# Routing and the writes of rows to slots, turn by turn inside the second linear product

## The chip, the cores and the metric
The kernel runs on one core of one Trainium2 chip. The metric is the time of one execution on the device, in microseconds, lower is better. Engines are named as in the profile: PE is TensorE's matmul, PEld its weight load, DVE is VectorE, ACT is ScalarE, POOL is GpSimd, SP is SyncE, whose queue issues most transfers.

## The reference
One graph layer and one mixture-of-experts layer over 6250 rows of 256 values, with 200,000 edges:

```python
xn = layernorm(x)
msg_sum = segment_sum(xn[src], dst); deg = segment_sum(1, dst)
agg = msg_sum / maximum(deg, 1)
f = gelu(agg @ W_l.T + b_l + xn @ W_r.T)
f = (f - mean(f)) * rsqrt(var(f) + 1e-5) * ln_gamma + ln_beta
x1 = x + f + xn
h = layernorm(x1)
probs = softmax(h @ gate_w + gate_b)          # 8 experts
idx, prb = argmax(probs), max(probs)
pos = running count of rows that chose the same expert, in row order
kept = pos < C                                 # C = 977 slots an expert
buf[idx, pos] = h for the kept rows
y = relu(buf @ w1 + b1) @ w2 + b2
out = x1 + nan_to_num(y[idx, pos] * prb * kept)
```

## The kernel before
The rows lie in 49 tiles of 128 partitions (the last has 106 rows); a group is 8 tiles, the seventh group is one tile. The kernel is one block with a program for each engine, and the order of the work is the order in which these programs are written; engines wait for each other at semaphores.

The stages are these. Up to about 888 us, rows are normalized, `xn @ W_r` is made and put away in `res_table`, the sums `x + xn + beta` in `rows_table`, and the messages are aggregated (28 tiles by counting matrices, 21 by gathered rows, L769) into `sums`. Then comes the stage that matters here, over the groups. SP loads a group of both tables back (L625, L626) and waits for it before it issues the next one. For each group:

- `linear2`: ACT makes the means (L1126), PE transposes them (L816 into `pT`), ACT copies them out (L1137), PE multiplies with W_l (L952) and adds the loaded `resid` through an identity product (L954), ACT takes the Gelu (L1141). PE waits for the group's load before its first transposes.
- `group2` on VectorE: moments of the Gelu (L1228, L1231), an rsqrt by a shift, a guess and three Newton steps (L1206 to L1219), the normalization with gamma (L1507), the sum into `rows` (L1511), moments and rsqrt of that sum, two copies of them into `rows` (L1516, L1517), and eight normalized tiles (L1519).
- `gate2`: PE transposes these tiles (L816 into `pH`), ACT copies them (L1148), PE multiplies with the gate weights (L969), and ACT copies the group's logits (L1150).

PE and ACT run it staggered: `linear2` of group 0, then for each g `linear2` of g + 1 and `gate2` of g, as hardware loops over pairs of groups with the last ones written out.

After all groups VectorE does the routing over all 49 x 8 logits at once: bias, largest, first of the largest (`picked`), the sum of the Exp that ACT takes (L1157), a scan of the tiles' counts, which PE makes with two products with a triangle and with ones (L978, L979), and from these the slot of each row. When all slots are found, POOL writes 49 tiles of rows with an indirect transfer each:

```python
pool.wait_ge(slots_ready, 2)
for t in range(NT):
    nc.gpsimd.indirect_dma_start(slot_table, ...slot_ix[0:n, t:t + 1]..., rows[0:n, t, :], ...)
```

SP issues the weights of the first two experts when the slots are found (L645 to L647), and the experts' rows (L653, L656) when all 49 writes have landed. Then a loop over the 8 experts follows, two at a time, with rows normalized (L1601), transposed, two linear products (L1001, L1014) and an indirect write of the result (L802).

Of the kernel before, what the change touches and what calls it, by code (L numbers as in the profile page):

```python
# [7 lines left out]
I32 = mybir.dt.int32  # L8
# [5 lines left out]
P = 128  # L14
# [14 lines left out]
PAIRS = (NT - 1) // (2 * G)  # L29
assert NT == PAIRS * 2 * G + 1  # L30
GROUPS = [(t0, min(G, NT - t0)) for t0 in range(0, NT, G)]
HALF = 4

TOK_TILES = -(-CAP // P)
# [113 lines left out]
STEPS = steps()  # L148
DENSE_DONE = {t: s for s, (_, t, dense, _) in enumerate(STEPS) if NT - 1 in dense}
# [5 lines left out]
GENERAL_STEP = next(k for k, b in enumerate(BATCHES) if b[0] == 6)  # L155
GENERAL_BLOCK = sum(len(s[3]) for s in STEPS[:GENERAL_STEP]) + 2
# [52 lines left out]


def groups(eng, body, own=None, per=0):

    with eng.Fori(0, PAIRS) as i:
        if own:
            own.enter(i, per)
        for b in range(2):
            body(i * (2 * G) + b * G, G, b, i * 2 + b)
    if own:
        own.leave(PAIRS)
    body(NT - 1, 1, 0, 2 * PAIRS)  # L220


def staggered(eng, ahead, body, own=None, per=0):

    ahead(0, G, 0, 0)
    with eng.Fori(0, PAIRS - 1) as i:
        if own:
            own.enter(i, per)
        for b in range(2):
            ahead(i * (2 * G) + (b + 1) * G, G, 1 - b, i * 2 + b + 1)  # L230
            body(i * (2 * G) + b * G, G, b, i * 2 + b)
    if own:
        own.leave(PAIRS - 1)
    t0, g = (PAIRS - 1) * 2 * G, 2 * (PAIRS - 1)
    for b in range(2):
        ahead(t0 + (b + 1) * G, G if b == 0 else 1, 1 - b, g + b + 1)
        body(t0 + b * G, G, b, g + b)
    body(NT - 1, 1, 0, 2 * PAIRS)
# [16 lines left out]
def gnn_moe(nc, x, src, dst, w_l, b_l, w_r, gamma, beta, gate_w, gate_b, w1, b1, w2, b2, out):  # L255
    ctx = ExitStack()
    with ctx:
# [87 lines left out]
        upper = sb("upper", [P, P])  # L345
        ones = sb("ones", [P, P])
        lane = sb("lane", [P, P])
# [20 lines left out]
        x2T = gath_flat[:, 0:2 * D].rearrange("p (b d) -> p b d", b=2)  # L368
# [9 lines left out]
        routing = sb("routing", [P, NT * X + 6 * NT])  # L378
        logits = routing[:, 0:NT * X].rearrange("p (t e) -> p t e", e=X)
        dst_ix = routing[:, 0:GATHER_COLS].bitcast(I32)  # L380
        small = routing[:, NT * X:].rearrange("p (k t) -> p k t", k=6)
# [30 lines left out]
        n8 = NT * X  # L412

        def route(k):
            return stage_flat[:, k * n8:(k + 1) * n8].rearrange(
                "p (t e) -> p t e", e=X)

        picked, score, descend, before, place = (route(k) for k in range(5))
        notfirst = route(5).rearrange("p t e -> p (t e)").rearrange("p (e t) -> p e t", e=X)
# [9 lines left out]
        b2_sb = [res[:, o + b * D:o + (b + 1) * D] for b in range(2)]  # L429
        o += 2 * D  # L430
# [44 lines left out]
        w_l_in, back, group_back = sem("w_l_in"), sem("back"), sem("group_back")  # L475

        sums_ready, mean_ready, xT_ps2, xT_sb2, f_ps, g_sb, x1_ready, x1_stored, x2_ready, gT_ps, gT_sb, gate_ps, gate_sb = (
            sem(s) for s in ("sums_ready", "mean_ready", "xT_ps2", "xT_sb2", "f_ps", "g_sb", "x1_ready", "x1_stored",
                             "x2_ready", "gT_ps", "gT_sb", "gate_ps", "gate_sb"))

        shifted, exped, picked_ready, counts_ps, slots_ready, dispatched = (sem(s) for s in (
            "shifted", "exped", "picked_ready", "counts_ps", "slots_ready", "dispatched"))
# [29 lines left out]
        def _(sp):  # L512
# [107 lines left out]

            sp.wait_ge(tile_summed, T)

            def load_back(t0, nt, b, g):
                at = bass.ds(t0, nt) if nt > 1 else slice(t0, t0 + 1)
                sp.dma_start(resid[:, at, :], res_table[:, at, :]).then_inc(back, 16)  # L625
                sp.dma_start(rows[:, at, 0:D], rows_table[:, at, :]).then_inc(back, 16)  # L626
                sp.wait_ge(back, g * 32 + 32)
                sp.sem_inc(group_back, 1)

            groups(sp, load_back)  # L630


            def store_x1(t0, nt, b, g):
                sp.wait_ge(x1_ready, g + 1)
                if nt == G:
                    sp.dma_start(out[bass.ds(t0 * P, G * P), :].rearrange("(t p) d -> p t d", p=P),
                                 rows[:, bass.ds(t0, G), 0:D]).then_inc(x1_stored, 16)
                else:
                    sp.dma_start(out[t0 * P:N, :], rows[0:LAST, t0, 0:D]).then_inc(x1_stored, 16)

            groups(sp, store_x1)

# [16 lines left out]
            sp.wait_ge(slots_ready, 2)  # L659
            for b in range(2):  # L660
                load_weights(b, b)
# [11 lines left out]
            sp.wait_ge(x1_stored, 16 * (2 * PAIRS + 1))  # L673
# [6 lines left out]
        def _(pool):  # L680
# [25 lines left out]
            own(nc.gpsimd.memset(ones[:, :], 1.0))  # L706
            own(nc.gpsimd.memset(ident[:, :], 0.0))
# [4 lines left out]
            nc.gpsimd.affine_select(out=upper[:, :], in_=ones[:, :], compare_op=ALU.is_ge, fill=0.0, base=0,  # L712
# [71 lines left out]
            pool.wait_ge(slots_ready, 2)  # L784
            pool.wait_ge(table_filled, 32)
            for t in range(NT):
                n = P if t < NT - 1 else LAST
                nc.gpsimd.indirect_dma_start(  # L788
                    slot_table, bass.IndirectOffsetOnAxis(ap=slot_ix[0:n, t:t + 1], axis=0), rows[0:n, t, :], None,
                    bounds_check=X * CAP - 1, oob_is_err=False).then_inc(dispatched, 16)  # L790


            pool.wait_ge(x1_stored, 16 * (2 * PAIRS + 1))
# [18 lines left out]
        def _(pe):  # L812
# [126 lines left out]
            def linear2(t0, nt, b, g):  # L939

                pe.wait_ge(group_back, g + 1)
                for j in range(nt + 1):
                    if j < nt:
                        pe.wait_ge(xT_sb2, t0 + j + 1)
                        pe.wait_ge(mean_ready, t0 + j + 1)
                        transpose_rows(pT[j % 2], stage[:, b, j, 0:D], P, xT_ps2)
                    if j > 0:
                        pe.wait_ge(xT_sb2, t0 + j + 2)
                        pe.wait_ge(g_sb, t0 + j)
                        c = (j - 1) % 2  # L950
                        for k in range(DK):
                            nc.tensor.matmul(pR[c][:, 0:D], xT[:, c, k * P:(k + 1) * P], w_l_sb[:, k, :],  # L952
                                             start=(k == 0), stop=False)
                        nc.tensor.matmul(pR[c][:, 0:D], ident[:, :],  # L954
                                         resid[:, bass.ds(t0 + j - 1, 1), :].rearrange("p a d -> p (a d)"),
                                         start=False, stop=True).then_inc(f_ps, 1)

            def gate2(t0, nt, b, g):
                for j in range(nt + 1):
                    if j < nt:  # L960
                        pe.wait_ge(x2_ready, t0 + j + 1)
                        pe.wait_ge(gT_sb, t0 + j + 1)
                        transpose_rows(pH[j % 2], stage[:, b, j, 0:D], P, gT_ps)
                    if j > 0:
                        pe.wait_ge(gT_sb, t0 + j + 2)
                        if j == 1:
                            pe.wait_ge(gate_sb, g + 1)
# [693 lines left out]
```

## Time and profile before

| | us |
|---|---|
| median of 3 runs (1617.61 to 1619.24) | 1618.65 |
| the profiled execution's own time | 1619.05 |
| its span, first to last instruction | 1617.2 |
| PE busy | 1265.1 (78%) |
| DVE busy | 996.6 (62%) |
| ACT busy | 474.3 (29%) |
| POOL busy | 744.8 (46%) |
| mean granted clock of TensorE | 0.905 |

A row of a timeline has the start, the length, the engine, the line and the operation with its output and input; `x8` merges eight in a row. In square brackets stand the idle time ahead of it on that engine and the one that ended it. The granted clock is a share of the full 2.4 GHz; 0.50 is the 1.2 GHz level.

### The profile page before, as it was taken

To read this page: it belongs to the slowest core of one execution; us is meant where nothing else is said; L and a number is where in the kernel's file an instruction comes from. 1 tells how busy PE (TensorE), PEld (TensorE's weight loads), DVE (VectorE), ACT (ScalarE), POOL (GpSimd) and SP (SyncE) were. 2 spreads that over 40 slices of the span, in tenths; PEclk is the share of its full clock that TensorE was granted. 3 is DMA by queue.
4 is the path that set the end of the run, shared out by engine and by line. 5 is a ranking of instruction groups with operands and counts; after the bars stand their busy time and mean duration, and the time that the engine had idled before them with its cause. 6 is when DMAs were issued, how large, how long until landed. Compare 5 with 4: busy or idle time off the path is not lost.

```text
span 1617.2 us, 24298 instructions
## 1 busy us (share of the span) xinstructions
PE 1265.1 (78%) x8473; PEld 1010.5 (62%) x8473; DVE 996.6 (62%) x2292; ACT 474.3 (29%) x1037; POOL 744.8 (46%) x656
## 2 busy tenths in 40 slices
PE   0125556999599998999999689730599999999995
PEld 0114444899499987888888578620276677567654
DVE  3786189998477776767664488840153564357436
ACT  0335451233133333333332444310222212321220
POOL 8145877887777787777770000027111121121112
PEclk9967779999799999999999868655699999999998
DMA  4535449223333333333330731033202202220200
GB/s 135 200 141 210 154 134 276 78 82 91 93 95 89 89 89 90 92 95 90 95 95 21 257 112 53 27 140 124 63 16 85 90 25 93 81 101 27 93 3 8
DMA packets 99973, 159.02 MB, mean 98 GB/s; under 512 B 19757, under 2 KB 77351, under 8 KB 99089
## 3 DMA queue, kind: packets, MB, share of 16 engines
q1 hardware_dynamic: 71300, 88.02, 16.3%
q0 software_dynamic: 27088, 68.62, 14.2%
q10 hardware_dynamic: 1472, 0.96, 0.2%
q8 instruction: 60, 0.98, 0.2%
q14 instruction: 53, 0.43, 0.1%
HBM read 106.26 MB, written 54.73 MB: 100 GB/s over the span
## 4 chain that ended last, share of the span: by engine, by line
PE 37%; POOL 32%; DVE 11%; issue 11%; SPq 4%; DMA 3%; ACT 1%; DVEq 0%; POOLq 0%; ACTq 0%
POOL gath L769 26%; PE pH L1001 13%; PE pR L1014 12%; DVE rows L1384 3%; POOL slot_table L788 2%; SPq L548 2%; PE pR L952 2%; PE pR L835 2%; PE pT L816 2%; POOL gath L702 1%; PE pR L877 1%; PE pR L878 1%; PE pG L969 1%; PE pR L954 1%; DVE bn L1228 1%
## 5 line engine op out<-in xcount | busy, mean ns | idle before, releaser
L769 POOL DMA_INDIRECT gath<-xn_table,stage x422 | 497.9, 1180 | 131.5 <-issue 128.2
L877 PE MATMUL pR<-res,rows 128*128 128x257 f16 x1372 | 312.8, 273 | 0.7 <-DVE sums L1435 0.7
L878 PE MATMUL pR<-res,rows 128*128 128x256 f16 x1372 | 312.8, 272 | 0.0
L1384 DVE TENSOR_TENSOR rows<-key,rows 128x1568 f16<-128x1568 f16 (+1 forms) x275 | 265.0, 964 | 0.0
L802 POOL DMA_INDIRECT out_rows<-res,stage x64 | 70.9, 1107 | 397.6 <-DVE res L1628 352.7
L1384 DVE TENSOR_TENSOR rows<-lane,rows 128x1024 f16<-128x1024 f16 (+1 forms) x275 | 188.0, 684 | 6.7 <-PE pT L862 4.7
L1102 ACT ACTIVATE rows<-pH 128x392 f16<-128x392 f32 x223 | 101.1, 495 | 251.6 <-PE pH L862 251.5
L788 POOL DMA_INDIRECT slot_table<-rows,slot_ix x49 | 48.9, 998 | 241.9 <-DVEq L1590 227.3
L1102 ACT ACTIVATE rows<-pT 128x392 f16<-128x392 f32 x224 | 102.0, 498 | 182.5 <-PE pT L862 181.1
L877 PEld LDWEIGHTS pR<-res,rows 128*128 128x128 f16 x1372 | 133.2, 97 | 16.4 <-issue 1.1
L878 PEld LDWEIGHTS pR<-res,rows 128*128 128x128 f16 x1372 | 133.6, 97 | 13.8
L862 PE MATMUL pH<-rows 128*128 128x196 f16 x1125 | 122.3, 250 | 20.0 <-DVE rows L1384 19.7
L835 PE MATMUL pR<-sums,xT 128*128 128x256 f32 x196 | 61.5, 450 | 94.3 <-ACT xT L1074 94.3
L1184 ACT ACTIVATE sums<-pH,b_now 128x465 f32<-128x465 f32 (+1 forms) x128 | 85.5, 668 | 153.2 <-PE pH L1001 153.2
L1601 DVE TENSOR_SCALAR res<-stage 128x256 f32<-128x256 f32 x64 | 21.6, 407 | 168.3 <-DMA stage<-slot_table 168.1
L862 PE MATMUL pT<-rows 128*128 128x196 f16 x1069 | 114.9, 248 | 9.6 <-DVE rows L1384 9.5
L862 PEld LDWEIGHTS pH<-rows 128*128 128x128 f16 x1125 | 97.7, 98 | 30.7 <-DVE rows L1384 24.2
L1014 PE MATMUL pR<-gath,sums 128*128 128x256 f32 (+1 forms) x512 | 115.7, 379 | 0.0
L1014 PE MATMUL pR<-res,sums 128*128 128x256 f32 (+1 forms) x512 | 114.7, 379 | 0.0
L1001 PE MATMUL pH<-sums,gath 128*128 128x512 f32 (+1 forms) x256 | 107.9, 583 | 0.6 <-ACT sums L1168 0.6
L1001 PE MATMUL pH<-sums,res 128*128 128x512 f32 (+1 forms) x256 | 105.5, 572 | 0.0
L835 PEld LDWEIGHTS pR<-sums,xT 128*128 128x128 f32 x196 | 40.9, 229 | 101.1 <-ACT xT L1074 96.6
(204 smaller groups left out, 1984.3 us busy)
## 6 DMA issues: line engine op xcount, KB each, us to landing
gath<-in_L_ffn_w SPq DMA_DIRECT2D x8, 1024.0 KB, 6.4
res<-in_L_ffn_w SPq DMA_DIRECT2D x8, 1024.0 KB, 7.5
slot_table<-fill SPq DMA_DIRECT2D x1, 7930.0 KB
stage<-slot_table SPq DMA_DIRECT2D x8, 910.0 KB
gath<-xn_table,stage POOLq DMA_INDIRECT x422, 2.9
code_table<-sums SPq DMA_DIRECT2D x8, 781.2 KB
rows<-in_x SPq DMA_DIRECT2D x6, 1024.0 KB, 9.7
xn_table<-res SPq DMA_DIRECT2D x6, 1024.0 KB
```

What stands on the lines that cost most here:

```text
L769: nc.gpsimd.indirect_dma_start(gath[:, (j % SLOTS) * COLS + k % COLS, 0:2 * D], None, xn_table, bass.IndirectOffsetOnAxis(ap=src_ix[:, k:k ...
L788: nc.gpsimd.indirect_dma_start(slot_table, bass.IndirectOffsetOnAxis(ap=slot_ix[0:n, t:t + 1], axis=0), rows[0:n, t, :], None, bounds_chec ...
L802: nc.gpsimd.indirect_dma_start(out, bass.IndirectOffsetOnAxis(ap=slot_rows[b][0:n, m, TOKEN:TOKEN + 1].bitcast(I32), axis=0), final[c][0:n ...
L835: done = nc.tensor.matmul(pR[c][:, 0:D], xT[:, c, k * P:(k + 1) * P], w_r_sb[:, k, :], start=(k == 0), stop=(k == DK - 1))
L862: done = nc.tensor.matmul(pC[g % COUNT_BANKS][:, half * GW:(half + 1) * GW], hot[:, slot, 0:P], hot[:, slot, P:HOT], start=first, stop=last)
L877: nc.tensor.matmul(pD[:, 0:CNT], of, pieces[:, h, D:D + CNT], start=first, stop=False)
L878: done = nc.tensor.matmul(pD[:, 0:D], of, pieces[:, h, 0:D], start=False, stop=last)
L1001: done = nc.tensor.matmul(pH[u % 2][:, 0:cn], w1_sb[b][:, k, f * P:(f + 1) * P], inT[:, k, c0:c0 + cn], start=(k == 0), stop=(k == DK - 1))
L1014: done = nc.tensor.matmul(pR[m % 2][0:n, 0:D], hidden[:, f, m * P:m * P + n], w2_sb[b][:, f, :], start=(f == 0), stop=(f == FK - 1))
L1102: nc.scalar.activation(at, of, ACT.Copy, scale=1.0 / COUNT_SCALE).then_inc(counts_taken, 1)
L1184: nc.scalar.activation(hidden[:, f, c0:c0 + cn], pH[u % 2][:, 0:cn], ACT.Relu, bias=b1_now[:, b, f:f + 1]).then_inc(hid_sb, 1)
L1384: done = nc.vector.tensor_tensor(v.rearrange("p n (a b) -> p n a b", b=4), like[:, :].rearrange("p (a b) -> p a b", b=4).unsqueeze(1).to_b ...
```

## The change
The second linear stage is written out without loops, in seven turns (six of 8 tiles, one of one), and the routing and the writes of a turn are made inside it.

- SP issues all 14 loads back at once, each turn with its own semaphore, then the weights of expert 0; after that the store of each turn's x1, and after the third of them the weights of expert 1. PE waits for a turn's load only before the first identity product of the turn.
- The degrees of all tiles but the last dense one and those after it are found one tile early, W_l and gamma are loaded during the aggregation.
- `group2` becomes `sum2` and `norm2`. The rsqrt has one operation less and writes straight into `rows`. VectorE normalizes the even tiles of a turn, ACT the odd ones.
- VectorE takes the logits from PSUM itself. `pick2` and `slot2` do the routing for 8 tiles. The count of earlier rows is made by PE in `place2`: in half-width numbers, a triangle product, one with the running counts (`carry`), and one with ones for each earlier tile, all added in PSUM.
- VectorE's order is `sum2(g)`, `pick2(g-1)`, `norm2(g)`, `slot2(g-1)`; PE's is `linear2(g+1)`, `place2(g-1)`, `gate2(g)`; ACT's is `linear2(g+1)`, the Exp of g-1, `gate2(g)`.
- POOL writes the eight tiles of a turn when its slots are found. The token numbers are copied into `rows` by POOL.

```diff
+TURN_TILES = [8, 8, 8, 8, 8, 8, 1]
+TURNS = [(sum(TURN_TILES[:g]), n) for g, n in enumerate(TURN_TILES)]
...
-            groups(sp, load_back)
+            for g, (t0, nt) in enumerate(TURNS):
+                sp.dma_start(resid[:, t0:t0 + nt, :], res_table[:, t0:t0 + nt, :]).then_inc(group_back[g], 16)
+                sp.dma_start(rows[:, t0:t0 + nt, 0:D], rows_table[:, t0:t0 + nt, :]).then_inc(group_back[g], 16)
...
-            pool.wait_ge(slots_ready, 2)
             pool.wait_ge(table_filled, 32)
-            for t in range(NT):
+            for g, (t0, nt) in enumerate(TURNS):
+                pool.wait_ge(slots_ready, g + 1)
+                for t in range(t0, t0 + nt):
...
+            def place2(g):
+
+                t0, nt = TURNS[g]
+                pe.wait_ge(picked_ready, g + 1)
+                if g > 0:
+                    pe.wait_ge(place_taken, g)
+                done = nc.tensor.matmul(pS[:, 0:nt * X], upper16[:, :], picked[:, g % 2, 0:nt, :], start=True,
+                                        stop=(nt == 1 and g == 0))
+                if g > 0:
+                    done = nc.tensor.matmul(pS[:, 0:nt * X], ones16[:, :],
+                                     carry[:, g % 2, :].unsqueeze(1).to_broadcast([P, nt, X]), start=False, stop=(nt == 1))
+                for s in range(1, nt):
+                    done = nc.tensor.matmul(pS[:, s * X:nt * X], ones16[:, :], picked[:, g % 2, 0:nt - s, :],
+                                            start=False, stop=(s == nt - 1))
+                done.then_inc(place_ps, 1)
+
+            linear2(0)
+            for g in range(len(TURNS)):
+                if g + 1 < len(TURNS):
+                    linear2(g + 1)
+                if g > 0:
+                    place2(g - 1)
+                gate2(g)
+            place2(len(TURNS) - 1)
...
+            def gate2(g):
+                t0, nt = TURNS[g]
+                act.wait_ge(norm2_found, g + 1)
+                for j in range(1, nt, 2):
+                    nc.scalar.activation(stage[:, g % 2, j, 0:D], rows[:, t0 + j, 0:D], ACT.Identity,
+                                         bias=rows[:, t0 + j, NMR:NMR + 1], scale=rows[:, t0 + j, RSTD:RSTD + 1]
+                                         ).then_inc(x2_odd, 1)
                 for j in range(nt):
                     act.wait_ge(gT_ps, t0 + j + 1)
                     act.wait_ge(gate_ps, t0 + j + 1)
                     nc.scalar.copy(x2T[:, j % 2, :], pH[j % 2][:, 0:D]).then_inc(gT_sb, 1)
...
+            def share2(g):
+                nt = TURNS[g][1]
+                act.wait_ge(shifted, g + 1)
+                v = shares[:, g % 2, 0:nt, :]
+                nc.scalar.activation(v, v, ACT.Exp).then_inc(exped, 1)
...
+            for g in range(len(TURNS)):
+                sum2(g)
+                if g > 0:
+                    pick2(g - 1)
+                norm2(g)
+                if g > 0:
+                    slot2(g - 1)
+            pick2(len(TURNS) - 1)
+            slot2(len(TURNS) - 1)
```

`pick2` has nine small operations (logits and bias, largest, difference, equal, times, largest, equal, sum over tiles, running count), `slot2` eight (sum of the shares, count times picked, reciprocal, sum, over, and three to the slot), on 8 to 64 elements a partition.

## Rows read from the trace of the kernel before

**Rows 1.** The page's chain that ended last, by line.
```profile
POOL gath L769 26%; PE pH L1001 13%; PE pR L1014 12%; DVE rows L1384 3%; POOL slot_table L788 2%; SPq L548 2%; PE pR L952 2%; PE pR L835 2%; PE pT L816 2%; POOL gath L702 1%; PE pR L877 1%; PE pR L878 1%; PE pG L969 1%; PE pR L954 1%; DVE bn L1228 1%
```
**Rows 2.** Busy time by stretch; the clock is the last but two.
```profile
888.00:1065.00 177.00, 142.31 (x686) 121.41 (x686) 132.02 (x546) 74.32 (x205) 0.00 (x0) 0.74 0.32 110
1065.00:1078.00 13.00, 2.98 (x4) 1.18 (x4) 10.31 (x25) 0.53 (x2) 0.00 (x0) 0.63 0.00 0
1078.00:1144.40 66.40, 0.00 (x0) 0.00 (x0) 0.00 (x0) 0.00 (x0) 48.90 (x49) 0.50 0.43 151
```
**Rows 3.** Timeline of PE: a turn's gate part, and a later one's first row.
```profile
982.43 0.60 PE L816 MATMUL pH<-ident,stage 128*128 128x128 f32 x4
...
987.09 0.67 PE L816 MATMUL pH<-ident,stage 128*128 128x128 f32 x2
988.26 0.67 PE L816 MATMUL pH<-ident,stage 128*128 128x128 f32 x2
...
991.37 1.09 PE L816 MATMUL pT<-ident,stage 128*128 128x128 f32 x4 [0.93 <-ACT stage L1126]
...
1030.06 0.60 PE L816 MATMUL pH<-ident,stage 128*128 128x128 f32 x4
```
**Rows 4.** Timeline of ACT in the same turn.
```profile
982.80 0.38 ACT L1141 ACTIVATE res<-pR 128x256 f32 x1 [0.92 <-PE pR L954]
...
995.88 0.37 ACT L1137 COPY xT<-pT 128x256 f32<-128x256 f32 x1 [2.37 <-PE pT L816]
```
**Rows 5.** Busy time in stretches of 4 us of that turn.
```profile
984.00:988.00 4.00, 4.00 (x31) 3.84 (x31) 3.65 (x21) 1.70 (x5) 0.00 (x0) 0.79 0.57 194
988.00:992.00 4.00, 3.07 (x15) 2.89 (x16) 3.73 (x15) 1.60 (x5) 0.00 (x0) 0.50 0.00 0
```
**Rows 6.** Timeline of VectorE in that turn.
```profile
983.44 2.71 DVE L1228 BATCH_NORM_STATS2 bn<-res 128x6 f32 x8 [1.48 <-ACT res L1141]
...
989.38 0.17 DVE L1219 SCALAR_TENSOR_TENSOR nmr<-mv,rs 128x8 f32<-128x8 f32 x1
...
996.39 2.71 DVE L1228 BATCH_NORM_STATS2 bn<-rows 128x6 f32 x8
...
1002.86 2.67 DVE L1519 TENSOR_SCALAR stage<-rows,rs,nmr 128x256 f32 x8
```
**Rows 7.** Timeline of ACT: eight normalized tiles, and the two later table loads.
```profile
47.08 4.04 ACT L1044 ACTIVATE gath<-rows,nmr,rs 128x256 f32<-128x256 f32 x8
...
900.73 1.28 ACT L1141 ACT_TABLE_LOAD   x1
902.03 0.38 ACT L1141 ACTIVATE res<-pR 128x256 f32<-128x256 f32 x1
...
1063.72 1.28 ACT L1157 ACT_TABLE_LOAD   x1
```
**Rows 8.** Timeline at the head of the stage, PE and VectorE.
```profile
895.83 1.09 PE L816 MATMUL pT<-ident,stage 128*128 128x128 f32 x4 [8.07 <-SPq L628]
...
898.82 1.06 PE L954 MATMUL pR<-res,ident 128*128 128x256 f32 x2
...
912.21 2.71 DVE L1228 BATCH_NORM_STATS2 bn<-res 128x6 f32 x8 [22.96 <-ACT res L1141]
```
**Rows 9.** Timeline of VectorE: the one-tile group, and one routing operation.
```profile
1057.44 0.43 DVE L1228 BATCH_NORM_STATS2 bn<-rows 128x6 f32<-128x256 f32 x1
...
1060.87 0.40 DVE L1519 TENSOR_SCALAR stage<-rows,rs,nmr 128x256 f32<-128x256 f32 x1
...
1064.81 0.56 DVE L1536 TENSOR_REDUCE routing<-routing 128x49 f32<-128x392 f32 x1
```
**Rows 10.** Timeline of POOL and SP: first and last of 49 writes, first read.
```profile
1078.35 1.02 POOL L788 DMA_INDIRECT slot_table<-rows,slot_ix  x1 [227.27 <-DVEq L1590]
...
1140.29 1.60 POOL L788 DMA_INDIRECT slot_table<-rows,slot_ix  x1 [0.30 <-issue]
1144.38 0.37 SPq L653 DMA_DIRECT2D stage<-slot_table  x1
```

More of the change, by code:

```diff
@@ L208, in leave @@
         self.n, self.off = self.start + self.per * trips, None
[L211 to L238, printed above, removed]
 class Range:
@@ L411, in gnn_moe @@
         assert o <= (NT + 1) * CNT, o
[L412 to L419, printed above, removed]
+        o = DK * F + FK * D
+        x2T = gath_flat[:, o:o + 2 * D].rearrange("p (b d) -> p b d", b=2)
+        o += 2 * D
+        b2_sb = [gath_flat[:, o + b * D:o + (b + 1) * D] for b in range(2)]
+        o += 2 * D
+        logits, score, place = (gath_flat[:, o + k * G * X:o + (k + 1) * G * X].rearrange("p (t e) -> p t e", e=X)
+                                for k in range(3))
+        o += 3 * G * X
+        shares = gath_flat[:, o:o + 2 * G * X].rearrange("p (b t e) -> p b t e", b=2, e=X)
+        o += 2 * G * X
+        picked = gath_flat[:, o:o + G * X].bitcast(F16).rearrange("p (b t e) -> p b t e", b=2, e=X)
+        o += G * X
+        carry = gath_flat[:, o:o + X].bitcast(F16).rearrange("p (b e) -> p b e", b=2)
+        o += X
+        turned = gath_flat[:, o:o + X]
+        o += X
+        largest, total, where, over, keep = (gath_flat[:, o + k * G:o + (k + 1) * G] for k in range(5))
+        o += 5 * G
+        best = gath_flat[:, o:o + 2 * G].rearrange("p (b t) -> p b t", b=2)
+        o += 2 * G
+        assert o <= SLOTS * COLS * GROW // 2
         slot_ix = sb("slot_ix", [P, NT], I32)
@@ L1515, in group2 @@
-                rsqrt(nt)
-                own(nc.vector.tensor_copy(rows[:, bass.ds(t0, nt), RSTD], rs[:, 0:nt]))
-                own(nc.vector.tensor_copy(rows[:, bass.ds(t0, nt), NMR], nmr[:, 0:nt]))
-                for j in range(nt):
-                    nc.vector.tensor_scalar(stage[:, b, j, 0:D], tile_rows(t0 + j), rs[:, j:j + 1], nmr[:, j:j + 1],
-                                            ALU.mult, ALU.add).then_inc(x2_ready, 1)
-                nc.vector.engine_nop().then_inc(x1_ready, 1)
@@ L1582, in _, with norm2 @@
-            own(nc.vector.tensor_tensor(keep, keep, over, ALU.add))
-            own.wait()
-            nc.vector.tensor_copy(slot_ix[:, :], keep).then_inc(slots_ready, 1)
+                nc.vector.engine_nop().then_inc(x1_ready, 1)
+            def norm2(g):
+                t0, nt = TURNS[g]
+                moments([rows[:, t0 + j, 0:D] for j in range(nt)])
+                rsqrt(nt, rows[:, t0:t0 + nt, RSTD], rows[:, t0:t0 + nt, NMR])
+                nc.vector.engine_nop().then_inc(norm2_found, 1)
+                for j in range(0, nt, 2):
+                    nc.vector.tensor_scalar(stage[:, g % 2, j, 0:D], rows[:, t0 + j, 0:D], rows[:, t0 + j, RSTD:RSTD + 1],
+                                            rows[:, t0 + j, NMR:NMR + 1], ALU.mult, ALU.add).then_inc(x2_even, 1)
```

312 lines of the change are left out of this document (160 added, 152 removed).

## The prediction, made before the change was run
> **What bounds the kernel now.** I read the chain that ended last first: the reader is to see that the gathers, the expert products and the row writes `slot_table L788` carry it, and that L788 stands on it at all [rows 1]. Then the busy time by stretch: after the aggregation come 177 us of the second linear stage, 13 us of routing and 66.4 us in which only POOL works, on 49 row writes [rows 2]. These writes go 1.29 us apart ((1140.29 - 1078.35) / 48), and the experts' rows are asked for 4.09 us after the last one starts [rows 10]. So everything from 1065 to 1144.38 is serial, and it is what the change puts inside the stage before it.
>
> In that stage a full turn takes 23.8 us (two from 982.43 to 1030.06) [rows 3]. From the gate transposes to the next linear transposes it is 8.94 us, the other 14.9 are `linear2`. TensorE's granted clock is at half its full level (0.50, the 1.2 GHz level) at the end of the gate part; a gate tile there costs 1.17 us (987.09 to 988.26), 0.46 of it before the product [rows 3, 5]. VectorE works 22.1 us a turn, from 983.44 to the end of the last normalized tile, and has waited 1.48 us for the last Gelu before it [rows 6]. So PE with ACT sets the turn, and VectorE is just behind.
>
> **Part by part.** I write L for the moment when PE goes from a `linear2` to what follows (982.43 in the turn shown).
>
> *The head.* PE now waits for the first load at the first identity product, not at the first transposes: 898.82 - 895.83 = 3.0 us earlier [rows 8]. The degrees, the first means and W_l come sooner, but they are there before that load either way. SP issues all 14 loads at once; the first pair still leads the queue, so I give this nothing. Each rsqrt loses one operation of 0.2 us with its gap and the two copies go: 0.7 us from the start of `sum2` to the end of the rsqrt of `norm2` [rows 6]. The first normalization is found at 912.21 - 3.0 + (1002.86 - 983.44) - 0.7 = 927.9.
>
> *The gate part.* ACT makes the four odd tiles before its first copy: 4.04 / 8 = 0.5 us each, 2.0 together [rows 7]. From turn 1 on Exp and Gelu alternate. Each of them has a table load of 1.28 us ahead of its first use now, so I charge a load at each change of function; Copy between them shows none [rows 7]. In a turn the last Gelu ends at L + 0.75 [rows 4]; then load 1.28, Exp 0.2, odd tiles 2.0, copy and handover 0.5: the first gate product is at L + 4.7. PE has done its nine small count products meanwhile (half-width data; some 1 us, at most 2). By then the clock is down (mean 0.79 over 984 to 988, 0.50 after) [rows 5]. Eight products of 0.71 and six pairs of transposes of 0.46 make 8.4: the part ends at L + 13.1, not L + 8.94. `linear2` follows at once, because ACT no longer copies the logits. Its Gelu load falls where ACT idles 2.37 us before its third copy [rows 4]; I charge 0.3. The turn is 13.1 + 14.9 + 0.3 = 28.3 us, 4.5 more than now.
>
> The Trainium skill, "ScalarE: Activation LUTs", section "What ACT_TABLE_LOAD costs", has a switch of sets at about 2.66 us, 1.38 of it a drain, and advises doing all work of one set before the other, which this change undoes. By its figure the time would be an estimated 1580. Here the Gelu starts 0.02 us after its load ends, so the trace shows the load and no drain [rows 7].
>
> *VectorE.* Removed a turn: four of eight row normalizations (1.3) and the 0.7 above. Added: nine operations of `pick2` and eight of `slot2`, on up to 64 elements. The bounds are 0.17 us (8 elements) and 0.56 (392 elements); the size is nearest the first, so I take 0.26 with the gap [rows 6, 9]: 17 x 0.26 = 4.4. That gives 22.1 - 2.0 + 4.4 = 24.5, under 28.3: hidden. At the upper bound (0.6 with the gap) the turn would be 30.3, 2.0 more. If PE got faster, VectorE would be late next, at 24.5.
>
> *The writes.* Eight take 10.3 us on POOL, hidden in 28.3. The stores of x1 and the weights of the first experts still end before the writes do; nobody waits for them. POOL's token copy has most of the stage to itself.
>
> *Positions.* Turn 0 has neither load: 927.9 + 2.5 + 8.4 + 14.9 = 953.7 is the third L, 28.3 more the fourth, 982.0, where it is 982.43 now. Two turns of 4.5 more: the sixth L comes at 1030.06 - 0.4 + 9.0 = 1038.7.
>
> *The tail, from the sixth L.* Count products and `slot2` of the turn before, 2.9; `sum2`, 12.8; `pick2`, 2.3: 18.0. First part of `norm2`, 5.9: 23.9 [rows 6]. Gate part of this turn, 2.5 + 8.4: 34.8. VectorE has done the one-tile `sum2` by then and takes `pick2` (2.6 with the wait), the one-tile `norm2` (1060.87 - 1057.44 with its even tile, less what goes: 3.5) and `slot2` (2.0): 42.9 [rows 9]. POOL starts 1.0 later. Eight writes of 1.29, and the forty-ninth starts at 54.2, its own slot long found. Plus 4.09: 58.3 [rows 10]. The experts' rows are asked for at 1038.7 + 58.3 = 1097.0, not 1144.38: 47.4 us earlier.
>
> *The experts.* Nothing in their loop moves. They begin at the low clock now and would again, since PE still stands idle before them.
>
> **Sum.** The profiled execution took 1619.05 us (span 1617.2 and 1.85 around it), 0.4 above the median of the runs, 1618.65. 1619.05 - 47.4 = 1571.7, against the median 1571.3. I say 1572.
>
> **Rivals.**
> - *The clock or the changes of function are kinder* (0.14). For it: the full level held through 4 us of gate work. Against it: it fell in the turn shown, and a longer pause will hardly hold it [rows 5]. Without loads a turn would lose 1.6, three turns 5: 1567. Without the fall a gate part would cost 4 less (five of them on the path) and `linear2` some 2.6 less (its first tiles run at the low level, and 5 of its 14.9 us are spent there; in four): 1542.
> - *ACT stands idle behind each load* (0.08). If it paused as long again as the load of 1.28 us, at Exp and at Gelu, three turns would be 2.6 longer: 1580. Against it: the Gelu that follows its load at once. The Trainium skill's page named above has this pause as its rule.
> - *Longer turns* (0.23). PE may stay at the low level through `linear2`, since the change lengthens the pause before it: a tile would cost twice what it does at the other, four linear parts on the path would be 10 longer each: 1612. Part of it, or small operations at their upper bound (3 x 2.0 and 4 in the tail: 1582), or writes that slow while VectorE works, give values between. Against it: the level rose after the pause of this turn too.
> - *Turns that no longer overlap* (0.04), the other side. `slot2` of a turn waits for count products that are queued on PE behind the next `linear2`, and the next `sum2` is queued behind that `slot2`. If this closed to a ring, a turn were the sum: `linear2` 15.2, counts 1, `slot2` 2, `sum2` 12.8, `pick2` 2.3, `norm2` 5.9, gate 10.9: 50 us, and three of them 65 more than in the forecast: 1637. It decides from a turn of 28.3 + 47.4 / 3 = 44 us. Against it: each `linear2` needs only the sums, a stage buffer used two turns before, and PE.
> - *The time does not move* (0.02): slots are found turn by turn, but the first write waits for something at the stage's end.
>
> **Numbers.** The forecast has 0.49, and its own range is 1560 to 1585 (loads free, to small operations at their upper bound). The range over all cases, with no more than 2 in 10 left out, is 1554 to 1596. Within 0.2% is about what a measurement of this kernel can't tell from no change. Faster 0.94, the same 0.02, slower 0.04.
>
> **What the profile of the changed kernel would show.** Turns of about 28 us between the first gate transposes; from turn 1 on a table load before each Exp, from turn 2 on one at each first Gelu, with ACT at work until L + 4.3; VectorE waiting for the last Gelu or for PE's counts; 49 writes in six bursts of eight and one single, the last nine alone after the stage; the first read of slot rows at about 1097. Turns near 24 would show ACT's additions hidden, turns over 31 the clock or VectorE; a gap between a load and its function would show the pause; writes over 1.4 us apart would show that POOL and VectorE disturb each other.

## The result, and the profile after

The changed kernel takes 1572.66 us (median of 4 runs, 1569.07 to 1573.08) against 1618.95 for the kernel before beside it: a ratio of 0.9707, 95% interval 0.9687 to 0.9726. The profiled execution took 1572.88 us, its span is 1571.1. The forecast was 1572.

Where the 46 us went is seen at one place, the end of the writes. POOL and SP in the timeline of the changed kernel, the sixth turn's burst, the forty-ninth write and the first read of the experts' rows:

```profile
1083.75 0.98 POOL L782 DMA_INDIRECT slot_table<-rows,slot_ix  x1 [5.74 <-DVE slot_ix L1604]
...
1094.06 1.60 POOL L782 DMA_INDIRECT slot_table<-rows,slot_ix  x1 [0.30 <-issue]
1098.12 0.39 SPq L629 DMA_DIRECT2D stage<-slot_table  x1
```

The read stood at 1144.38 before [rows 10], so it comes 46.3 us earlier. Behind it nothing moved: 1572.88 - 1098.12 = 474.8 us to the end, 1619.05 - 1144.38 = 474.7 before. The writes are as many as they were; forty of them now have their slots by 1067, and only nine are left for the end, 1.29 us apart as before. Under the turns they go a little slower: the second burst takes 9.55 us from its first start to its eighth (989.40 to 998.95, 1.36 each), with single gaps of up to 1.59 us. The prediction had named over 1.4 us as the sign that POOL and VectorE disturb each other; what causes these gaps wasn't looked into, and they are hidden.

What a turn looks like, first PE (L, as in the prediction, is the moment when PE goes from a `linear2` to what follows; here 985.12). The rows are those between one `linear2` and the next, with the first gate product at 989.54:

```profile
985.12 0.19 PE L979 MATMUL pS<-gath,upper 128*128 128x64 f16 x1
985.15 0.19 PE L982 MATMUL pS<-gath,ones 128*128 128x64 f16 x1
985.18 0.32 PE L985 MATMUL pS<-gath,ones 128*128 128x56 f16 x7
985.36 0.42 PE L810 MATMUL pH<-ident,stage 128*128 128x128 f32 x2
987.82 0.44 PE L810 MATMUL pH<-ident,stage 128*128 128x128 f32 x2 [2.04 <-ACT stage L1164]
989.54 0.61 PE L969 MATMUL pG<-gate_w_sb,gath 128*128 128x8 f32 x4 [1.29 <-ACT gath L1170]
...
995.26 0.67 PE L810 MATMUL pH<-ident,stage 128*128 128x128 f32 x2
995.72 1.72 PE L969 MATMUL pG<-gate_w_sb,gath 128*128 128x8 f32 x8
997.29 1.09 PE L810 MATMUL pT<-ident,stage 128*128 128x128 f32 x4
...
1003.80 1.10 PE L947 MATMUL pR<-w_l_gamma,xT 128*128 128x256 f32 x4 [0.73 <-ACT res L1158]
...
1012.52 0.19 PE L979 MATMUL pS<-gath,upper 128*128 128x64 f16 x1
```

The nine count products take 0.24 us together (985.12 to 985.36). PE then waits twice, 2.04 us for the first odd tile and 1.29 for the first copy, and once more, 0.73, for the first Gelu of the next `linear2`. ACT in the same turn says why:

```profile
985.32 0.38 ACT L1158 ACTIVATE res<-pR 128x256 f32<-128x256 f32 x1 [0.91 <-PE pR L951]
985.72 1.28 ACT L1176 ACT_TABLE_LOAD   x1
987.02 0.26 ACT L1176 ACTIVATE gath<-gath 128x64 f32<-128x64 f32 x1
987.18 2.06 ACT L1164 ACTIVATE stage<-rows 128x256 f32<-128x256 f32 x4
989.14 0.61 ACT L1170 COPY gath<-pH 128x256 f32<-128x256 f32 x2
```

Last Gelu, table load, Exp, four odd tiles, copy, without a gap anywhere: the chain of the prediction, L + 4.42 where it had L + 4.7. The Exp starts 0.02 us after its load ends, as the Gelu did in [rows 7]. VectorE waits for this Exp too, with an idle time of 3.9 to 5.0 us in each of four turns:

```profile
987.30 0.22 DVE L1590 TENSOR_REDUCE gath<-gath 128x8 f32<-128x64 f32 x1 [5.00 <-ACT gath L1176]
1014.71 0.22 DVE L1590 TENSOR_REDUCE gath<-gath 128x8 f32<-128x64 f32 x1 [3.90 <-ACT gath L1176]
```

The granted clock (last but two) in stretches of 2 us. It is whole until 991, through both waits and up to the third gate product, then at the 1.2 GHz level until 1001, which takes in the first tile of the next `linear2`:

```profile
989.00:991.00 2.00, 1.46 (x13) 1.38 (x13) 2.00 (x7) 1.13 (x4) 1.29 (x2) 0.99 0.04 15
991.00:993.00 2.00, 2.00 (x12) 2.00 (x12) 1.68 (x14) 0.74 (x2) 1.66 (x2) 0.50 0.33 119
...
999.00:1001.00 2.00, 2.00 (x6) 1.56 (x5) 2.00 (x6) 0.44 (x2) 0.95 (x1) 0.50 0.37 133
1001.00:1003.00 2.00, 2.00 (x11) 1.48 (x9) 1.75 (x9) 1.40 (x2) 0.00 (x0) 0.95 0.45 159
```

A gate tile costs 0.62 us at the full level and 1.17 at the half; a turn was 28.53 us (L 956.59 to 985.12), then twice 27.4 (to 1039.89).

### The profile page after: what moved, and what is told of

It is laid out like the page before. It is cut to its first block, busy times and chain, and to the rows that moved or that the text cites. A ratio compares the mean times of both kernels' runs of the same rounds, so it can differ in the third digit from the quotient of the medians.

```text
span 1571.1 us, 23825 instructions
## 1 busy us (share of the span) xinstructions
PE 1270.7 (81%) x8524; PEld 1016.8 (65%) x8524; DVE 1003.2 (64%) x2331; ACT 495.7 (32%) x1068; POOL 750.0 (48%) x658
## 4 chain that ended last, share of the span: by engine, by line
PE 40%; POOL 31%; issue 9%; DVE 9%; SPq 4%; DMA 4%; ACT 3%; POOLq 0%; DVEq 0%; ACTq 0%
POOL gath L758 27%; PE pH L1018 14%; PE pR L1031 13%; DVE rows L1403 3%; PE pR L947 2%; SPq L541 2%; PE pR L829 2%; PE pT L810 2%; PE pG L969 2%; POOL gath L690 2%; PE pR L951 1%; PE pR L871 1%; PE pR L872 1%; PE pH L810 1%; DMA load_table<-starts 1%
## 5 line engine op out<-in xcount | busy, mean ns | idle before, releaser
L1403 DVE TENSOR_TENSOR rows<-lane,rows 128x1024 f16<-128x1024 f16 (+1 forms) x275 | 188.9, 687 | 10.2 <-PE pT L856 8.1
L1653 DVE COPY_PREDICATED res<-res 128x256 f32<-128x256 int32 x192 | 86.0, 448 | 28.8 <-DVE res L1653 9.5
```

The source lines that it names most:

```text
L1403: done = nc.vector.tensor_tensor(v.rearrange("p n (a b) -> p n a b", b=4), like[:, :].rearrange("p (a b) -> p a b", b=4).unsqueeze(1).to_b ...
L1653: own(nc.vector.copy_predicated(y, mask[k][0:n, :], v[0:n, :]))
```

## The experiments

The times of one kernel differ by some 10 us between runs of one set (1613.54 to 1623.91 for the kernel before), and the profiles show that much of it lies before the changed stage: the first rows reach PE at 894.9 in one profile and at 901.6 in another, with the same code ahead of them. So each experiment is read in its trace from that arrival on, and the time of the whole stands beside it. The columns are the arrival of the first rows, and from there on the third L, the sixth L and the first read of the experts' rows, each counted from the one before it; the third L to the sixth is three turns. (In the two rows with turns of 5 and 4 the sixth L comes early, because the third of these turns ends on a `linear2` of five tiles.)

```
                          arrival  to 3rd L  to 6th L  to read   sum    median   ratio to before, interval
changed kernel             898.63    57.96     83.30    58.23   199.49  1572.66  0.9707 (0.9687-0.9726)
changed kernel, again      901.57    59.26     84.03    58.24   201.53  1575.75  0.9726 (0.9701-0.9751)
late writes                897.43    59.52     84.06   113.73   257.31  1628.81  1.0052 (1.0033-1.0072)
no Exp                     900.17    59.31     76.31    56.82   192.44  1566.65  0.9668 (0.9634-0.9701)
odd tiles between copies   897.94    57.97     78.42    57.44   193.83  1566.05  0.9667 (0.9634-0.9699)
waits filled               894.94    57.68     75.92    58.26   191.86  1565.08  0.9679 (0.9645-0.9714)
waits and tiles filled     896.99    57.64     72.75    58.24   188.63  1560.19  0.9641 (0.9609-0.9673)
wait at transposes         898.58    60.29     82.90    58.26   201.45  1573.81  0.9723 (0.9682-0.9764)
VectorE normalizes all     899.18    58.04     75.59    57.10   190.73  1561.17  0.9644 (0.9612-0.9675)
turns of 5 and 4           898.97    58.08     78.79    57.64   194.51  1571.03  0.9714 (0.9680-0.9748)
all parts filled           898.35    53.45     73.32    58.84   185.61  1558.37  0.9623 (0.9592-0.9653)
filled, and 5 and 4        899.19    53.40     68.74    60.30   182.44  1556.68  0.9608 (0.9583-0.9633)
```

From the read to the end of the span every profile has 472 to 474 us, so what the sum loses, the time loses.

**The changed kernel again**, on the chip of the last two experiments.

> The changed kernel again, unaltered, on the chip of the two runs beside it. Every theory: 1569 to 1574 us, 199.5 us from the first identity product to the read of rows, turns of 28.5 and 27.4 us. What differs between its runs should lie ahead of the first identity product (the aggregation ended between 886.5 and 891.9 us in the profiles so far).

Its median, 1575.75, is 3 us above the first and above the range expected; its profiled execution is 4.7 longer (1577.60 for 1572.88). Of that 2.9 is the later arrival, as expected, but 2.0 us lie behind it (59.26 and 84.03 for 57.96 and 83.30), where nothing should have differed. Here the clock does: it rises 3.6 us after the arrival in one and 5.3 after it in the other. Windows of 2 us, first the changed kernel (arrival 898.63), then the same kernel again (arrival 901.57):

```profile
901.00:903.00 2.00, 2.00 (x9) 1.64 (x8) 0.00 (x0) 1.93 (x4) 0.00 (x0) 0.70 1.09 359
903.00:905.00 2.00, 2.00 (x12) 1.75 (x11) 0.00 (x0) 1.54 (x6) 0.00 (x0) 1.00 1.09 428
```
```profile
905.00:907.00 2.00, 2.00 (x7) 1.53 (x7) 0.00 (x0) 1.48 (x5) 0.00 (x0) 0.53 1.12 399
907.00:909.00 2.00, 2.00 (x12) 1.75 (x11) 0.00 (x0) 1.14 (x4) 0.00 (x0) 1.00 0.96 388
```

So differences of 2 us in the sum are within what one kernel shows, and below I only lean on larger ones.

**Late writes.** The routing stays in the turns, but POOL waits for all slots first.

```diff
-                pool.wait_ge(slots_ready, g + 1)
+                pool.wait_ge(slots_ready, len(TURNS))
```

> GpSimd waits for the slots of all 49 tiles before its first write; everything else stands as in the changed kernel, routing in turns included. Forecast's theory (the gain is that the writes lie under the turns): the slots of the last tile come at 1086.6 us as in the changed kernel's trace, then 49 writes 1.29 us apart, so the last one starts near 1149.5 and the read of rows near 1153.5 instead of 1098.1: a time near 1572.7 + 55.4 = 1628 us, slower than the kernel before (1619). Rival (interleaving the routing is itself the gain and the writes mostly ride along): a time under 1600. Rival (writes under the turns slow VectorE): the turns get shorter than 27.4 us once no write runs in them, and the time ends nearer to 1618.

The read comes at 1154.74 and the time is 1628.81, slower than before the change by 0.52% (0.33 to 0.72).

```profile
1088.70 1.03 POOL L782 DMA_INDIRECT slot_table<-rows,slot_ix  x1 [199.31 <-DVE slot_ix L1604]
1090.04 1.00 POOL L782 DMA_INDIRECT slot_table<-rows,slot_ix  x1 [0.30 <-issue]
```

The whole gain is the overlap of the writes. The rest of the change taken together, the earlier head and the routing in turns, costs 8 us net (1628.81 against 1620.73 for the kernel before beside it). The turns are no shorter without writes (84.06 against 83.30 and 84.03), and VectorE's 25 sums into `rows` (L1539) between 985 and 1086 take 481 ns each in both traces: the rival in which writes slow VectorE is out.

**No Exp.** A Copy takes the place of the Exp, so the probabilities are not the reference's.

```diff
-                nc.scalar.activation(v, v, ACT.Exp).then_inc(exped, 1)
+                nc.scalar.activation(v, v, ACT.Copy).then_inc(exped, 1)
```

> The Exp of the shares is replaced by a Copy, so the probabilities are not the reference's; no table load is left between the turns. Forecast's theory: a load costs its own 1.28 us and nothing behind it. Gone in each turn are 1.28 us ahead of the odd tiles and the 0.73 us that TensorE waited for the first Gelu: 2.0 us for each of four turns and 1.3 for the fifth, the read of rows 8 to 9 us earlier, time near 1564 (1562 to 1567). Rival (ScalarE idle behind each load): nothing idle can be gone that the trace did not show, but if idle time is hidden in the Exp or Gelu, 3.3 us or more a turn, time under 1560. Rival (loads are hidden under TensorE or VectorE, which wait for something else): within 1.5 us of 1572.7.

PE waits 0.61 us for the odd tile instead of 2.04 (PE, in its turn that begins at 984.38):

```profile
985.64 0.44 PE L810 MATMUL pH<-ident,stage 128*128 128x128 f32 x2 [0.61 <-ACT stage L1164]
987.37 0.95 PE L969 MATMUL pG<-gate_w_sb,gath 128*128 128x8 f32 x4 [1.29 <-ACT gath L1170]
```

That is 1.43 less, and the 0.73 ahead of the first Gelu is gone: 2.2 a turn from the waits, 2.3 to 2.6 measured (83.30 or 84.03, less 76.31, over 3), the sum 7 to 9 us less. A pause behind each load would have had to give 3.3 or more. So the load ahead of the Exp costs its own length on the path, the one ahead of the Gelu 0.73 of its 1.28 us, and neither shows a pause behind it.

**Odd tiles between copies.** ACT makes odd tile 1, then one odd tile after each of the first copies.

```diff
-                for j in range(1, nt, 2):
-                    nc.scalar.activation(stage[:, g % 2, j, 0:D], ..., ACT.Identity, ...).then_inc(x2_odd, 1)
+                odd(1)
                 for j in range(nt):
...
                     nc.scalar.copy(x2T[:, j % 2, :], pH[j % 2][:, 0:D]).then_inc(gT_sb, 1)
+                    odd(2 * j + 3)
```

> ScalarE normalizes odd tile 1, then copies the first transposes, and makes tiles 3, 5 and 7 between copies; no work is added or taken. Forecast's theory (the gate part waits for the four odd tiles before its first product, 2.06 us of ScalarE): the first gate product comes 1.5 us earlier in each of six gate parts, and the tiles behind it are set by TensorE (0.6 us at the full clock, 1.17 at the half), not by ScalarE's 0.4 + 0.5: 1.2 to 1.5 us a turn, time near 1565 (1563 to 1568). Rival (ScalarE then is late with tiles 3, 5, 7 or with the copies): the wait only moves, time within 2 us of 1572.7. Rival (less idle on TensorE lets the clock stay up longer, too): up to 3 us a turn, time 1556 to 1562.

The first gate product follows the transposes at once, with no wait of its own, 2.98 us after L (981.86) instead of 4.42:

```profile
984.56 0.44 PE L810 MATMUL pH<-ident,stage 128*128 128x128 f32 x2 [2.04 <-ACT stage L1166]
984.84 0.59 PE L969 MATMUL pG<-gate_w_sb,gath 128*128 128x8 f32 x4
```

Three turns are 4.9 us shorter (1.6 a turn), the sum 5.7, the time as expected. The four odd tiles ahead of the first copy are a real cost, but an avoidable one: it is their place, not their work.

**Waits filled.** In turns 1 to 4 PE computes products into a transposed buffer that nobody reads any more: four ahead of the second transposes, three ahead of the first gate product.

```diff
+            def pad(n, cols):
+                for _ in range(n):
+                    nc.tensor.matmul(pT[0][:, 0:cols], ident[:, :], w_l_sb[:, 0, 0:cols], start=True, stop=True)
...
                 for j in range(nt + 1):
+                    if j == 1 and g in range(1, 5):
+                        pad(4, D)
...
                     if j > 0:
+                        if g in range(1, 5):
+                            pad(*(3, D) if j == 1 else (0, 0))
```

> In turns 1 to 4 TensorE computes four products of 256 columns whose result nobody reads ahead of the second tile's transposes of a gate part, and three ahead of the first gate product, so that its waits of 2.04 and 1.29 us are filled; the output is unchanged. Clock theory (the granted clock falls from 1.00 to 0.50 about 5.5 us into each gate part because TensorE idled 3.3 us there, and it costs five tiles x 0.55 us and 1.9 us at the start of linear2): the clock stays at 1.00 longer, up to 4.6 us a turn less on TensorE, of which VectorE's 24.5 us of work a turn let through some 2.9: 4 turns x 2.9, time near 1561 (1559 to 1566). Rival (what lowers the clock is the gate part's narrow products themselves, idle or not): the fall stays where it is, and the fillers cost 0 to 0.5 us a turn, time 1572 to 1575.

The fillers take what had been waits; the first gate product stands at L + 4.43, as before. But the clock now stays whole through most of the gate part, falls at about 986.8 in its last tile and is low in the next `linear2` (windows of 4 us; L is 977.38, the gate part ends at 987.13):

```profile
981.00:985.00 4.00, 4.00 (x33) 3.41 (x31) 3.72 (x20) 2.44 (x8) 2.72 (x3) 1.00 0.18 67
985.00:989.00 4.00, 3.96 (x24) 3.30 (x24) 3.69 (x15) 2.78 (x9) 3.09 (x4) 0.72 0.28 100
989.00:993.00 4.00, 4.00 (x12) 3.18 (x11) 3.96 (x11) 1.61 (x3) 2.61 (x3) 0.50 0.25 89
993.00:997.00 4.00, 4.00 (x21) 3.34 (x21) 3.57 (x14) 3.21 (x9) 0.00 (x0) 0.93 0.69 243
```

Turns are 2.5 us shorter, a little under the 2.9 expected; the clock theory holds, except that the fall is put off and not avoided. In windows of 1 us it comes 10.2, 9.4 and 8.0 us after L in three turns, against 3.6, 5.8 and 5.7 in the changed kernel.

**Waits and tiles filled.** One more unread product of 128 columns in each gate tile but the first, so seven a turn (not eight, as I wrote below).

```diff
                         if g in range(1, 5):
-                            pad(*(3, D) if j == 1 else (0, 0))
+                            pad(*(3, D) if j == 1 else (1, 128))
```

> As the run with fillers, and one more unread product of 128 columns in each of the eight tiles of gate parts 1 to 4 (1.7 us of TensorE a turn at the full clock). With fillers alone the clock fell some 5 us later, in the first tiles of the second linear product. If it is the narrow gate products that let the clock fall, it now stays at 1.00 through the turn: 1.7 us dearer in the gate part, 2.7 to 3 us cheaper in the linear product, so a turn of 24.0 to 24.5 us (VectorE's own work is 23.5), first identity product to read of rows 188 to 191 us (191.9 with fillers alone, 199.5 in the changed kernel). If the clock falls whatever TensorE does there: turns of 27 us, 198 us or more, a time of about 1570.

Now the clock doesn't fall in the turn at all; two windows where it did, and VectorE's only idle time in the turn:

```profile
985.00:989.00 4.00, 4.00 (x40) 4.00 (x39) 3.41 (x23) 2.06 (x6) 3.08 (x4) 1.00 0.29 105
989.00:993.00 4.00, 3.79 (x23) 3.19 (x23) 3.96 (x11) 2.85 (x8) 3.09 (x4) 1.00 0.20 73
```
```profile
981.06 0.22 DVE L1598 TENSOR_REDUCE gath<-gath 128x8 f32<-128x64 f32 x1 [0.72 <-ACT gath L1184]
```

PE does more and is done sooner: three turns of 24.25 us each. VectorE has 24.25 - 0.72 = 23.5 us of work in it, so it is the next bound, where the prediction had it (at 24.5). Whether the narrow products themselves let the clock fall, or the short gaps around them, this run doesn't part; it shows that more columns between them hold it.

**Wait at the transposes.** PE waits for a turn's rows where it did before the change.

```diff
+                pe.wait_ge(group_back[g], 32)
                 for j in range(nt + 1):
...
-                        if j == 1:
-                            pe.wait_ge(group_back[g], 32)
```

> TensorE waits for a turn's rows before the first transposes of the turn's linear product, as in the kernel before, instead of at the first identity product; nothing else changes. In the later turns the rows have long arrived. Forecast's theory: the transposes and four products that lie under the wait for the first rows cost 2.8 us again, once: time 1575.5 (1574.5 to 1576.5). Rival (the head sets nothing, since VectorE waits for later rows anyway): within 1 us of 1572.7.

In the trace the term is there: the first moments of VectorE come 16.28 us after the arrival, against 13.49 in the changed kernel and 14.35 in its second profile (16.38 before the change). In the time it isn't to be told: 1573.81 lies between the changed kernel's two medians, and of the 2.8 us only 2.0 are left in the sum against the one profile and none against the other. This run decides nothing on the time. PE in this kernel, with no wait left at the identity product:

```profile
898.58 1.09 PE L810 MATMUL pT<-ident,stage 128*128 128x128 f32 x4 [8.04 <-issue]
...
901.57 1.06 PE L950 MATMUL pR<-res,ident 128*128 128x256 f32 x2
```

**VectorE normalizes all.** ACT has no odd tiles; VectorE makes eight tiles instead of four.

```diff
-                for j in range(1, nt, 2):
-                    nc.scalar.activation(stage[:, g % 2, j, 0:D], ..., ACT.Identity, ...).then_inc(x2_odd, 1)
...
-                for j in range(0, nt, 2):
+                for j in range(nt):
                     nc.vector.tensor_scalar(stage[:, g % 2, j, 0:D], ...).then_inc(x2_even, 1)
```

> VectorE normalizes all eight tiles of a turn (4 more of 0.33 us), ScalarE none, so ScalarE goes from the Exp straight to the copies. Forecast's theory: the first gate product comes 1.8 us earlier in each gate part and VectorE's work of a turn goes from 23.5 to 24.9 us, still under the turn: turns of about 25.6 us, 1.3 us later in the last, read of rows 6 to 8 us earlier, time near 1566 (1564 to 1568). Rival (VectorE is close enough to the bound that its 1.35 us come back through the slots and the next turn): within 2 us of 1572.7.

It gave more than expected, 8.8 us in the sum and 1561.17 in time. Turns of 25.36, 23.83 and 26.40 us, and VectorE's wait for the Exp in the first of them down to 0.53 us:

```profile
984.76 0.22 DVE L1582 TENSOR_REDUCE gath<-gath 128x8 f32<-128x64 f32 x1 [0.53 <-ACT gath L1168]
```

Giving half of the tiles to ACT was thus a loss in this change: VectorE had 4 to 5 us to spare in each turn, and ACT, between Gelu and gate, had none.

**Turns of five and four tiles at the end.**

```diff
-TURN_TILES = [8, 8, 8, 8, 8, 8, 1]
+TURN_TILES = [8, 8, 8, 8, 8, 5, 4]
```

> The last two turns have five and four tiles instead of eight and one. In the changed kernel nine writes of 1.29 us follow the slots of the sixth turn (1082.8 us), and these set the read of rows. With five tiles those slots come about 8 us earlier and its writes are done early; the slots of the last four tiles come near 1088 and four writes follow: read of rows 1096 to 1097 instead of 1098.1, time 1570 to 1572. Rival (the last turn's second linear product and gate part of four tiles run one behind the other without cover): read 3 to 6 us later, time 1576 to 1579.

The slots of the last four tiles come at 1084.55, 3.5 us earlier than I had them, and the last write at 1089.40:

```profile
1085.53 0.98 POOL L782 DMA_INDIRECT slot_table<-rows,slot_ix  x1 [0.80 <-DVE slot_ix L1604]
...
1089.40 1.60 POOL L782 DMA_INDIRECT slot_table<-rows,slot_ix  x1 [0.31 <-issue]
```

The sum is 5.0 us less, more than the 1 to 2 expected. The median, 1571.03, shows only 1.6 of it, within the scatter of both; the gain stands in one trace and not in the times.

**All parts filled.** Fillers in gate parts 0 to 5, and fourteen ahead of parts 0 and 5, where PE waits 6 us for VectorE.

```diff
+                    if j == 0:
+                        pad({0: 14, 5: 14}.get(g, 0), D)
+                    if j == 1 and g in range(1, 6):
+                        pad(4, D)
...
+                        if g in range(0, 6):
+                            pad(*(3, D) if j == 1 else (1, 128))
```

> The fillers in gate parts 0 to 5: fourteen unread products of 256 columns ahead of gate parts 0 and 5 (TensorE waits 6.0 us at each), four ahead of the second transposes of parts 1 to 5, three ahead of the first gate product and one of 128 columns in each tile. Clock theory: part 0 runs at 1.00 as well, so that VectorE's wait of 3.9 us for the first Exp shrinks, and part 5 too, so that its wait of 4.7 us for the sixth turn's gate products shrinks by 3 to 4: 188.6 - 3.5 - 3.5 = 181 to 183 us from the first identity product to the read of rows, time near 1554. Rival (the fillers themselves hold up a gate part that VectorE needs at once): 187 us or more, 1560 or more.

The sum is 185.6 us, between what the theory (181 to 183) and the rival (187 or more) had. Part 0 gave 4.2 us (53.45 for 57.64). Part 5 gave nothing and lost 0.6 (58.84 for 58.24): the clock had fallen before the fillers came (0.50 from 1042 to 1046, 0.66 to 1050), so they ran at the low level at first, and PE was still in them when its tile was ready. The row of 9.02 us is the fourteen fillers, two instructions each. The first gate product stands 12.67 us after the counts, where it was 9.39 without them; the tiles behind it then ran at the full level, so that VectorE's wait for the last of them is 5.33 us for 4.71. PE, and the first read:

```profile
1042.82 0.23 PE L989 MATMUL pS<-gath,upper 128*128 128x64 f16 x1 [4.65 <-DVE gath L1586]
...
1043.17 9.02 PE L956 MATMUL pT<-w_l_gamma,ident 128*128 128x256 f32 x28
1052.03 0.38 PE L810 MATMUL pH<-ident,stage 128*128 128x128 f32 x2
...
1055.49 0.51 PE L979 MATMUL pG<-gate_w_sb,gath 128*128 128x8 f32 x4
...
1083.96 0.39 SPq L629 DMA_DIRECT2D stage<-slot_table  x1
```

**Filled, and turns of five and four**, fourteen fillers ahead of part 0 alone.

```diff
-TURN_TILES = [8, 8, 8, 8, 8, 8, 1]
+TURN_TILES = [8, 8, 8, 8, 8, 5, 4]
...
+                    if j == 0:
+                        pad({0: 14}.get(g, 0), D)
```

> Fillers in gate parts 0 to 5 (fourteen ahead of part 0) and turns of 8, 8, 8, 8, 8, 5 and 4 tiles together. If the two gains add up: 188.6 with fillers, less 3.5 for part 0, less 5.0 for the turns, 179 to 182 us from the first identity product to the read of rows, a time near 1553 (1550 to 1556). Rival (both take the same wait of the tail, VectorE's for the sixth turn): 184 us, near 1557.

182.4 us, just above what was expected if the gains add, and below the rival's 184. With the gains as measured, 188.63 - 4.24 - 4.98, it would be 179.4, so 3 of the 5 us of the turns are lost. VectorE now stands idle for only some 9 of the 120 us between the third L and the last slots (24 of 130 in the changed kernel), so there is little left that a faster PE can give; this was read in the trace and not tested. The time, 1556.68 (1552.73 to 1557.37), is just above its range, and 19 us below the changed kernel beside it. The intervals of these two don't touch. It has the lowest median of all; from the kernel with all parts filled its interval doesn't part it.

## Why the prediction was right

By its own steps, against the profiled execution of the changed kernel:

- *The head.* PE waits at the identity product, and the transposes and four products lie under that wait; from the arrival of the rows to VectorE's first moments 13.49 us, 16.38 before: 2.9 for the predicted 3.0. The rows themselves arrived at 898.63, not at 895.83: the aggregation ended 2.7 us later. I found no step of the change that does it, and profiles with the same code ahead of this point scatter by more (894.94 to 901.57). But eleven of the twelve are later than the one of the kernel before, half of them by 2.8 us or more, so a part may come from the change; it stays open.
- *Positions.* From the arrival to the third L 57.96 (the prediction has 953.7 - 895.83 = 57.9). Three turns 83.3, not 85.0.
- *The gate part.* First gate product at L + 4.42 (4.7), the rest 7.75 (8.4), since the first tiles still ran at the full clock, which the prediction had down by then: 12.2 in place of 13.1. The count products are 0.24 us, where I had allowed one. In the turn before it the clock fell sooner, and the part was 13.2 (956.59 to 969.79).
- *`linear2` and its Gelu load.* I charged 0.3 us; PE waits 0.73, and 969.79 to 985.12 is 15.3 for the predicted 15.2.
- *VectorE.* 23.5 us a turn (28.53 - 5.00) for 24.5, hidden as said. The small operations are where it was too dear: the nine of `pick2` take 2.3 us (1001.12 to 1003.40) and the eight of `slot2` 1.3 (987.30 to 988.57), 3.6 for the predicted 4.4.
- *The writes and the tail.* Six bursts and one single; the last write at L + 54.17 (54.2), the read 4.06 later (4.09).
- *The experts.* Nothing moved: 474.8 us from the read to the end, 474.7 before.

So 1098.12 stands for 1097.0: 2.8 us from the later arrival, 1.7 back from shorter turns. The agreement to 1 us is partly luck, since the same kernel gave 1575.75 in another set of runs. What was right is the mechanism, and the size of each step to about 1 us. The range's ends, 1560 and 1585, lie 7 and 3 us beyond the cases that the prediction names for them (1567 and 1582).

The rivals. *Kinder clock*: true in small part, a gate part of 12.2 us for 13.1; what it would be worth, the fillers showed (11 us with VectorE as the next bound, 15 with the 4.2 of part 0; the 1542 of the prediction left VectorE's 23.5 us out). *ACT idle behind each load*, the rule of the Trainium skill, "ScalarE: Activation LUTs", section "What ACT_TABLE_LOAD costs": the loads are there, 1.28 us each, two to a turn, and cost 7 to 9 us in all, but the drain of 1.38 us that the section adds is in none of the loads of this stage: a function that had nothing to wait for starts 0.02 us behind its load. The page's advice not to alternate, in its section "Table sets: the hidden batching unit", holds with the smaller price. *Longer turns*: no; writes don't slow VectorE, and the level rose in the first tile or two of each `linear2`. *Turns that no longer overlap* and *no move*: no; the turns overlap, and the first write waits only for its own turn's slots. The late writes show what it would have been otherwise: 1628.81, slower than before.

## What to carry to other kernels

A serial tail of transfers is worth what it overlaps with, and the work that makes the overlap possible may itself cost time (8 us net here, with 56 gained by the overlap). When a stage is interleaved, look at the one engine that the chain goes through twice in a turn (ACT, between Gelu and gate) and keep from it what a waiting engine can do: giving all eight normalizations to VectorE, or only setting ACT's four between copies, was worth 6 to 9 us. And ask of each short wait of TensorE what it does to the granted clock after it.

## What the runs showed of the hardware

- The clock can be bought. TensorE with unread products in its waits and between its narrow gate products kept 1.00 through the turn, and a turn with some 4.5 us of added work (seven products of 0.43 us, seven of 0.22) was 3 us shorter (24.25 for 27.4). Filling the waits alone put the fall off, from 3.6 to 5.8 us after L to 8.0 to 10.2. Without the Exp the waits were shorter, and yet the clock fell 4.1, 3.1 and 3.9 us after L in the same three turns (0.87 over 986 to 988, 0.50 behind it, for the L at 984.38): idle time alone doesn't tell when it falls.
- Fillers put where the clock is already down run at half speed and come out late: the fourteen ahead of part 5 put its first product off by 3.3 us, of which 0.6 was left at the read.
- The same program's clock rises at different times after the same wait: 3.6 and 5.3 us after the arrival in two profiles, which is 0.9 us of difference by the first gate transposes (32.63 and 33.48 us after the arrival).
- A table load starts as soon as ACT is free, 0.02 us behind the last Gelu, and doesn't wait for what its function waits for. If the function has nothing to wait for, it follows 0.02 us behind the load; if it has, the load is hidden in that wait. So it is in the changed kernel ahead of the last `linear2`, whose Gelu stands 1.61 us behind its load, waiting for PE:

```profile
1053.18 1.28 ACT L1158 ACT_TABLE_LOAD   x1
1056.07 0.38 ACT L1158 ACTIVATE res<-pR 128x256 f32<-128x256 f32 x1 [1.61 <-PE pR L951]
```
